# First attention of a four-layer convolution kernel: undivided exponentials go to the values, their sums come from TensorE, VectorE divides the attended values

## The chip, the cores and the metric

The kernel runs on the 8 cores of one Trainium2 chip. Each core computes one half (28 rows) of one of four images; the cores exchange nothing. The metric is the device time of the slowest core, in microseconds.

## The reference, cut to what matters

Four layers of convolutions run one after the other on images of 32 channels and 56x56 pixels. The change touches the first step of the first layer, an attention within windows of 7x7 pixels:

```python
Qw = to_win(conv(xp, wq))          # windows x 16 channels x 49 tokens
Kw = to_win(conv(xp, wk))
Vw = to_win(conv(xp, wv))
attn = softmax(einsum('bci,bcj->bij', Qw, Kw) * 16 ** -0.5, axis=-1)
ow = einsum('bij,bcj->bci', attn, Vw)
out = bn(conv(from_windows(ow), wo), go, bo, 1e-05)
```

What comes after it (a second, gated attention, depthwise convolutions, three residual steps, a near attention over nine neighbours, a piecewise quadratic activation) takes the output of this step, directly or through the layers between.

## The kernel before, in words

The program is written by hand for each engine: each engine runs its own list of instructions in order, and semaphores hold an instruction back until another engine's result is there. Nothing reorders anything.

A core has 64 windows. They are held in four quarters of 16 windows, 32 channels of each quarter on 32 partitions. The attention works on them in `GROUPS` = 4 groups of 16 windows (4 window columns in each of the 4 quarters). A group's scores lie in two PSUM banks as 8 slots (`SLOTS`) of 49 tokens (`TOK`) over 113 partitions (`TALL`: one window on partitions 0 to 48, one on 64 to 112), with 16 columns of values behind each slot (`KVW` = 65).

For each group, in this order:

- **TensorE, `scores`** (L551 to L569): four products of 260 columns. The scores of group 3 reuse the banks of group 0 and wait until these are read (L559 to L561).
- **VectorE** (L1039 to L1061): the row maximum (L1045), scores less the maximum (L1049), and after the exponential the row sum (L1036), its reciprocal (L1058: 8 numbers on each partition) and the product of the two (L1060). The loop is skewed: the sum, the reciprocal and the product of a group come after the maximum or the difference of the next one.
- **ScalarE** (L1385 to L1407): the exponential (L1389), four copies of the values out of PSUM (L1394), the copy of the turned probabilities out of PSUM (L1400), the copy of the attended values out of PSUM (L1405).
- **TensorE, `turn_probs`** (L571 to L580): four transposes of 113 columns, once the product of L1060 has signalled `p_ready`. Two PSUM banks (2 and 3) take turns.
- **TensorE, `attend`** (L582 to L597): eight products of 49 columns into bank 6 (`ATTEND_BANK`), once the turned probabilities are in SBUF (`t_ev`) and the group before has left the bank (`pv_ev`).

The order on TensorE (L599 to L635) is: scores 0 to 3, turn 0, attend 0, turn 1, turn 2, attend 1, turn 3, attend 2, the first half of the output projection for two quarters (`project_out(0, 0)`), attend 3, the rest of the projection. Ahead of each turn stand idle products on zeros (`TURN_IDLE` = 2, 2, 6, 2), which compute nothing. `project_out(h, 1)` waits until all four groups have left the attend bank (L609). VectorE adds the projection to the image (L1069, `map_a`), and the gate convolution on TensorE (L645) reads that.

Of the kernel before, what the change touches and what calls it, by code (L numbers as in the profile page):

```python
# [22 lines left out]
ALU = mybir.AluOpType  # L23
ACT = mybir.ActivationFunctionType
AX = mybir.AxisListType
# [3 lines left out]
MID, WIN = CH // 2, 7  # L29
# [12 lines left out]
TOK = WIN * WIN  # L42
GROUPS = NWIN // 4
SLOTS = 2 * QUARTERS
SCORE_BANKS = [4, 6, 0, 4]
TURN_BANKS, ATTEND_BANK = [2, 3], 6
KVW = TOK + MID
TALL = 64 + TOK
KVC = 8 * TOK
# [53 lines left out]
SPREADS_BEFORE = [[4], [5], [6, 7, 8], [], [], []]  # L103
SLOPE = 0.2
EPS = 1e-5
TURN_IDLE = [2, 2, 6, 2]
IDLE = 256


# [87 lines left out]
def program(nc, d):  # L197
    ctx = ExitStack()
    with ctx:
        def sb(name, shape, dt=F32):  # L200
            return ctx.enter_context(nc.sbuf_tensor(name, shape, dt))
# [4 lines left out]
        psum = ctx.enter_context(nc.psum_tensor("psum", [128, 8, 512], F32))  # L206
# [4 lines left out]
        for pk, parts in PACKS.items():  # L211
            t = pack_sb[pk] = sb("w_" + pk, [128, sum(parts.values())])
# [40 lines left out]
        sx = sb("scores", [128, GROUPS, SLOTS, 64])  # L253
        srow = sb("score_rows", [128, GROUPS, 3, SLOTS])
        at_sb = sb("probs_turned", [128, GROUPS, SLOTS // 2, TALL])
        vb_sb = sb("values", [128, GROUPS, SLOTS // 2, 2, 64])
        ow = sb("attended", [128, 2 * QW * 2])

# [122 lines left out]
        def copies_needed(t):  # L383
# [5 lines left out]
        names = """in_qk in_wv in_xw0 in_xw1 in_ident in_vec in_xp in_tab in_ones in_fix  # L389
            zero_first zero_g zero_kv zero_kv_pool zero_sx zero_maps  # L390
            g_mm g_sb kv_mm kv_act kv_dve kv_v scaled xb kb_wide
            s_mm s_max s_sub s_exp s_v s_sum s_rec p_ready t_mm t_ev pv_mm pv_ev
            wo_mm x1_ready wt_mm gt_raw gt_in gt_step gt_sub gt_exp   gt_ready gt_tr gt_ev
            wp_mm wp_act x1_pairs
            prep_mm zero_qk2 prep_sb prep_done d23_w identb
# [9 lines left out]
        S = {n: sem(n) for n in names + ["in_" + pk for pk in PACKS]}  # L405
# [111 lines left out]
        def _(pe):  # L517
# [15 lines left out]
            def idle(n, bk):  # L533


                for _ in range(n):
                    nc.tensor.matmul(psum[:, bk, 0:IDLE], zeros[:, 0:128], zeros[:, :], start=True, stop=True)  # L537
# [32 lines left out]

            def turn_probs(g):  # L571

                pe.wait_ge(S["p_ready"], g + 1)
                if g >= 2:
                    pe.wait_ge(S["t_ev"], g - 1)
                for n in range(SLOTS // 2):
                    mm = nc.tensor.transpose(psum[:, TURN_BANKS[g % 2], n * TALL:(n + 1) * TALL],
                                             sx[0:TALL, g, 2 * n:2 * n + 2, :].rearrange("p s t -> p (s t)"),
                                             ident[0:TALL, 0:TALL])
                mm.then_inc(S["t_mm"], 1)  # L580

            def attend(g):  # L582

                pe.wait_ge(S["t_ev"], g + 1)
                if g == 0:
                    pe.wait_ge(S["s_v"], 8)
                    pe.wait_ge(S["s_sub"], 2)
                else:
                    pe.wait_ge(S["s_v"], 4 * (g + 1))
                    pe.wait_ge(S["pv_ev"], g)  # L590
                for k2 in range(2):
                    for h, pair in ((h, pair) for h in range(2) for pair in range(2)):
                        n, c0 = 2 * k2 + pair, (2 * k2 + h) * TOK
                        mm = nc.tensor.matmul(psum[64 * pair:64 * pair + 64, ATTEND_BANK, c0:c0 + TOK],
                                              vb_sb[0:TALL, g, n, h, :], at_sb[0:TALL, g, n, 64 * h:64 * h + TOK],
                                              start=True, stop=True, skip_group_check=True)
                mm.then_inc(S["pv_mm"], 1)  # L597

# [24 lines left out]
            for i in range(GROUPS + 1):  # L623
                if i == 1:
                    attend(0)
                if i < GROUPS:
                    idle(TURN_IDLE[i], 3 if i == 0 else 7)
                    turn_probs(i)
                if i >= 2:
                    if i == GROUPS:  # L630
                        project_out(0, 0)
                    attend(i - 1)
# [8 lines left out]
            for o in range(9):  # L641
                dr, dc = o // 3 - 1, o % 3 - 1
                for b in range(QUARTERS):
                    r = 1 + dr + QROWS * b
                    mm = nc.tensor.matmul(psum[32 * b:32 * b + 32, 2, 0:QW], wt[:, o, :],  # L645
                                          PA[:, r:r + QROWS, 1 + dc:1 + dc + HALF],
                                          start=(o == 0), stop=(o == 8), skip_group_check=True)
# [132 lines left out]
            for k, (r0, nr) in enumerate(C1_CHUNKS):  # L780
                h = r0 // CROWS
# [228 lines left out]
        def _(dve):  # L1010
# [9 lines left out]
            for b in range(QUARTERS):  # L1020
                q = slice(32 * b, 32 * b + 32)
                nc.vector.tensor_copy(G[q, q], psum[q, 7, 0:32]).then_inc(S["g_sb"], 1)
            dve.wait_ge(S["zero_kv"], 2)
            dve.wait_ge(S["zero_kv_pool"], 2)
            for k in range(2):
# [5 lines left out]
                                          ).then_inc(S["kv_dve"], 1)  # L1031


            def row_sums(g):
                dve.wait_ge(S["s_exp"], g + 1)
                nc.vector.tensor_reduce(srow[0:TALL, g, 1, :], sx[0:TALL, g, :, 0:TOK], AX.X, ALU.add  # L1036
                                        ).then_inc(S["s_sum"], 1)

            for i in range(GROUPS + 1):  # L1039
                if i < GROUPS:  # L1040
                    bk = SCORE_BANKS[i]
                    sv = psum[0:TALL, bk:bk + 2, 0:4 * KVW].rearrange("p n (s c) -> p n s c", c=KVW)
                    mx = srow[0:TALL, i, 0, :]
                    dve.wait_ge(S["s_mm"], i + 1)
                    nc.vector.tensor_reduce(mx, sv[:, :, :, 0:TOK], AX.X, ALU.max).then_inc(S["s_max"], 1)  # L1045
                    if i >= 1:
                        row_sums(i - 1)
                    dve.wait_ge(S["s_max"], i + 1)
                    nc.vector.tensor_tensor(sx[0:TALL, i, :, 0:TOK].rearrange("p (n s) t -> p n s t", n=2),  # L1049
                                            sv[:, :, :, 0:TOK], mx.rearrange("p (n s) -> p n s", n=2).unsqueeze(3)  # L1050
                                            .to_broadcast([TALL, 2, 4, TOK]), ALU.subtract).then_inc(S["s_sub"], 1)
                if i == GROUPS:
                    row_sums(i - 1)
                if i >= 1:
                    g = i - 1
                    pr = sx[0:TALL, g, :, 0:TOK]
                    dve.wait_ge(S["s_sum"], g + 1)
                    nc.vector.reciprocal(srow[0:TALL, g, 2, :], srow[0:TALL, g, 1, :]).then_inc(S["s_rec"], 1)  # L1058
                    dve.wait_ge(S["s_rec"], g + 1)
                    nc.vector.tensor_tensor(pr, pr, srow[0:TALL, g, 2, :].unsqueeze(2)  # L1060
                                            .to_broadcast([TALL, SLOTS, TOK]), ALU.mult).then_inc(S["p_ready"], 1)  # L1061


            dve.wait_ge(S["xb"], 1)
# [44 lines left out]
            for k, (first, n) in enumerate(two_chunks(GATE_SPLIT, PAIRS)):  # L1109
# [7 lines left out]
                m = n - n // 3  # L1117
# [235 lines left out]
        def _(act):  # L1353
# [27 lines left out]


            act.wait_ge(S["zero_sx"], 3)
            owv = ow[:, :].rearrange("p (y r x c) -> p y x r c", y=2, r=WIN, x=8)
            for i in range(GROUPS + 2):  # L1385
                if i < GROUPS:
                    act.wait_ge(S["s_sub"], i + 1)
                    t = sx[0:TALL, i, :, 0:TOK]
                    nc.scalar.activation(t, t, ACT.Exp, scale=MID ** -0.5).then_inc(S["s_exp"], 1)  # L1389
                    bk = SCORE_BANKS[i]  # L1390
                    for h in range(2):
                        svh = psum[64 * h:64 * h + TOK, bk:bk + 2, 0:4 * KVW].rearrange("p n (s c) -> p n s c", c=KVW)
                        for odd in range(2):
                            nc.scalar.copy(vb_sb[64 * odd:64 * odd + TOK, i, :, h, 32 * odd:32 * odd + MID]  # L1394
                                           .rearrange("p (n s) m -> p n s m", n=2),
                                           svh[:, :, odd::2, TOK:KVW]).then_inc(S["s_v"], 1)
                if 1 <= i < GROUPS + 1:
                    g = i - 1
                    act.wait_ge(S["t_mm"], g + 1)
                    nc.scalar.copy(at_sb[:, g].rearrange("p n t -> p (n t)"), psum[:, TURN_BANKS[g % 2], 0:4 * TALL]  # L1400
                                   ).then_inc(S["t_ev"], 1)
                if i >= 2:
                    g2 = i - 2
                    act.wait_ge(S["pv_mm"], g2 + 1)
                    nc.scalar.copy(owv[:, g2 // 2, 4 * (g2 % 2):4 * (g2 % 2) + 4],  # L1405
                                   psum[:, ATTEND_BANK, 0:4 * TOK].rearrange("p (x r c) -> p x r c", x=4, r=WIN)
                                   ).then_inc(S["pv_ev"], 1)  # L1407


            act.wait_ge(S["wt_mm"], 1)  # L1410
# [369 lines left out]
```

## Time and profile before

| | us |
|---|---|
| median of 3 runs | 149.0 (148.62 to 149.08) |
| profiled execution, its own time | 148.92 |
| its span on the slowest core (core 0) | 146.8 |
| spans of the 8 cores | 145.0 to 146.8 |
| TensorE busy in the span | 126.8 (86%) |
| VectorE busy | 85.9 (59%) |
| ScalarE busy | 71.6 (49%) |
| GpSimd busy | 33.5 (23%) |

The span runs from the first to the last instruction of the core; the execution's own time is 2.1 us longer. Times in the trace are counted from the span's start. Instructions that follow each other on VectorE can overlap by a little in the trace, since one is still writing while the next one reads.

### The profile page before, as it was taken

How to read it: one execution, taken by the hardware profiler on the slowest of the kernel's cores; microseconds unless marked ns; L12 is line 12 of the kernel's file. 1: busy time of each engine (PE TensorE's matmuls, PEld its weight loads, DVE VectorE, ACT ScalarE, POOL GpSimd, SP SyncE). 2: the span in 40 equal slices, each digit the busy share in tenths (PEclk: the TensorE clock that was granted, in tenths of full speed). 3: DMA queues.
4: the chain of work that ended last, by engine and by line, in shares of the span. 5: the costliest groups of instructions: out<-in, count | busy, mean ns of one | idle time of the engine just before them, and what ended most of it. 6: DMA issues, size and time to landing. Idle time of an engine off the chain costs nothing.

```text
span 146.8 us, 3401 instructions; the slowest of 8 cores (145.0 to 146.8 us)
## 1 busy us (share of the span) xinstructions
PE 126.8 (86%) x1423; PEld 68.1 (46%) x1423; DVE 85.9 (59%) x197; ACT 71.6 (49%) x144; POOL 33.5 (23%) x48
## 2 busy tenths in 40 slices
PE   6985898997979699999989599998998897885791
PEld 4554676663334344454458474244354573322240
DVE  5399903349500576859753516835947835777951
ACT  4648830355364798758654457423007209915300
POOL 8619500000000000000016003404544006940300
PEclk9999999999999999999999999999999999999999
DMA  4799930000000000000000000000000000282001
GB/s 120 165 270 294 336 106 4 4 0 4 0 4 0 0 0 0 0 0 4 0 0 4 0 4 0 0 4 0 0 0 0 4 2 0 59 147 71 4 0 55
DMA packets 4510, 6.13 MB, mean 42 GB/s; under 512 B 768, under 2 KB 3344, under 8 KB 4496
## 3 DMA queue, kind: packets, MB, share of 16 engines
q1 hardware_dynamic: 4320, 5.91, 14.8%
q8 instruction: 11, 0.18, 0.5%
q10 hardware_dynamic: 176, 0.02, 0.1%
q14 instruction: 3, 0.02, 0.0%
HBM read 5.52 MB, written 0.40 MB: 40 GB/s over the span
## 4 chain that ended last, share of the span: by engine, by line
PE 57%; DVE 22%; ACT 7%; issue 4%; DMA 4%; SPq 2%; POOL 1%; DVEq 0%; ACTq 0%
PE psum L707 23%; DVE reached L1295 4%; PE psum L525 4%; DVE near_products L1229 3%; PE psum L926 3%; DMA weighted<-scratch 3%; PE psum L786 2%; PE psum L645 2%; PE psum L537 2%; PE psum L531 2%; SPq L431 2%; PE psum L875 2%; DMA qk_weights<-qk 1%; POOL weighted L494 1%; DVE weighted L1265 1%
## 5 line engine op out<-in xcount | busy, mean ns | idle before, releaser
L707 PE MATMUL psum<-keys_and_wv_then_pairs,w_w 128*64 128x392 f32 (+4 forms) x144 | 25.5, 506 | 1.3 <-DVE keys_and_wv_then_pairs L1147 1.1
L707 PEld LDWEIGHTS psum<-keys_and_wv_then_pairs,w_w 128*64 128x64 f32 x144 | 11.6, 135 | 14.5 <-issue 11.6
L926 PE MATMUL psum<-reached,act_tables 128*32 128x392 f16 (+2 forms) x288 | 14.4, 308 | 4.2 <-DVE reached L1295 4.1
L470 POOL COPY map_c<-keys_and_wv_then_pairs 32x392 f32<-32x392 f32 (+1 forms) x8 | 3.0, 371 | 60.3 <-DVE keys_and_wv_then_pairs L1184 59.8
L537 PE MATMUL psum<-idle_zeros 128*128 128x256 bf16 x91 | 14.5, 296 | 1.0 <-DVE table_warmer L1012 1.0
L537 PEld LDWEIGHTS psum<-idle_zeros 128*128 128x128 bf16 x91 | 8.3, 105 | 5.7 <-issue 3.1
L926 PEld LDWEIGHTS psum<-reached,act_tables 128*32 128x32 f16 x288 | 5.8, 95 | 10.8 <-DVE reached L1295 6.8
L707 PE MATMUL psum<-keys_and_wv_then_pairs,w_dw 128*64 128x336 f32 (+2 forms) x48 | 8.6, 506 | 2.2 <-DVE keys_and_wv_then_pairs L1118 1.1
L1540 ACT ACTIVATE argument<-psum,vectors 128x392 f16<-128x392 f32 (+2 forms) x6 | 3.0, 532 | 14.8 <-PE psum L896 8.5
L504 POOL TENSOR_SCALAR above_first_break<-argument 128x392 f16<-128x392 f16 (+2 forms) x6 | 7.0, 1186 | 12.7 <-ACT argument L1540 12.7
L1170 DVE TENSOR_SCALAR keys_and_wv_then_pairs<-psum,vectors 64x392 f32<-64x392 f32 (+5 forms) x15 | 8.2, 548 | 2.3 <-PE psum L707 2.2
L1470 ACT ACTIVATE keys_and_wv_then_pairs<-psum,vectors 64x392 f32<-64x392 f32 (+5 forms) x15 | 7.8, 517 | 2.9 <-PE psum L707 2.7
L1484 ACT ACTIVATE keys_and_wv_then_pairs<-psum 64x392 f32<-64x392 f32 (+5 forms) x15 | 6.5, 435 | 4.4 <-PE psum L707 4.2
L1360 ACT ACT_TABLE_LOAD x5 | 6.4, 1283 | 1.7 <-PEq L1763 1.6
L1295 DVE TENSOR_SCALAR reached<-argument_copies,vectors 128x1568 f16<-128x1568 f16 (+2 forms) x12 | 7.0, 639 | 0.4
L1186 DVE TENSOR_SCALAR keys_and_wv_then_pairs<-psum 64x392 f32<-64x392 f32 (+3 forms) x10 | 5.0, 500 | 3.4 <-PE psum L707 3.3
L707 PEld LDWEIGHTS psum<-keys_and_wv_then_pairs,w_dw 128*64 128x64 f32 x48 | 3.9, 136 | 6.2 <-issue 5.3
L1560 ACT ACTIVATE reached<-weighted,vectors 128x1568 f16<-128x1568 f16 x2 | 3.2, 1606 | 5.0 <-DMA weighted<-scratch 3.8
L1560 ACT ACTIVATE reached<-argument_copies,vectors 128x1568 f16<-128x1568 f16 (+2 forms) x4 | 5.2, 1299 | 0.8 <-DVE argument_copies L1287 0.7
L875 PE MATMUL psum<-weighted,w_c 128*128 128x420 f32 x12 | 5.1, 533 | 0.2 <-POOL weighted L494 0.2
L786 PE MATMUL psum<-keys_and_wv_then_pairs,w_c 128*32 128x112 f32 (+1 forms) x144 | 4.8, 285 | 0.4 <-DVE keys_and_wv_then_pairs L1184 0.4
L1295 DVE TENSOR_SCALAR reached<-weighted,vectors 128x1568 f16<-128x1568 f16 x6 | 4.2, 750 | 1.6 <-DMA weighted<-scratch 1.6
(196 smaller groups left out, 231.2 us busy)
## 6 DMA issues: line engine op xcount, KB each, us to landing
weighted<-scratch SPq DMA_DIRECT2D x8, 98.0 KB, 3.2
w_l<-pack_l SPq DMA_DIRECT2D x1, 576.0 KB, 10.0
w_dw<-pack_dw SPq DMA_DIRECT2D x2, 256.0 KB, 9.4
w_gate<-pack_gate SPq DMA_DIRECT2D x1, 464.0 KB, 8.6
x_windows<-xw SPq DMA_DIRECT2D x2, 196.0 KB, 2.8
x_parity<-xp SPq DMA_DIRECT2D x1, 392.0 KB, 5.5
near_products<-xq SPq DMA_DIRECT2D x1, 392.0 KB, 7.3
w_w<-pack_w SPq DMA_DIRECT2D x2, 192.0 KB, 9.1
```

Of the source, the lines that this page charges most:

```text
L504: nc.gpsimd.tensor_scalar(above[:, u, 0:n], xh[:, u, 0:n], BREAKS[0], None, ALU.is_ge).then_inc(S["above"], 1)
L537: nc.tensor.matmul(psum[:, bk, 0:IDLE], zeros[:, 0:128], zeros[:, :], start=True, stop=True)
L707: mm = nc.tensor.matmul(psum[MAIN[h], bk, 0:n * SIDE], w[:, x, h, :], maps[h][:, span(h, first, n, entries), x:x + SIDE], start=(x == 0 an ...
L786: mm = nc.tensor.matmul(psum[32 * j:32 * j + 32, C1_BANKS[k], 0:nr * HALF], c1_w[:, x, h, 32 * (1 - p):32 * (1 - p) + 32], X[h][:, r:r + n ...
L875: nc.tensor.matmul(psum[:, 6, 0:XW], W["v"], weighted[:, n, :], start=(n == V_ORDER[0]), stop=(n == V_ORDER[-1]), skip_group_check=True).t ...
L926: mm = nc.tensor.matmul(psum[32 * j:32 * j + 32, bk, 0:n], tab[:, coef, s, :], masks[:, u % 2, s, j, 0:n], start=(s == 0), stop=(coef == 0 ...
L1170: op = nc.vector.tensor_scalar(dst, src, bias, 0.0, ALU.add, ALU.max)
L1295: nc.vector.tensor_scalar(masks[:, u % 2, s, :, 0:n], argument_copies(u), vcol(f"t{s}"), None, ALU.is_ge).then_inc(S["mask_set"], 1)
L1360: nc.scalar.activation(warm[:, :], warm[:, :], func)
L1470: op = nc.scalar.activation(dst, src, ACT.Relu, bias=bias)
L1484: op = nc.scalar.activation(dst, src, ACT.Relu if step == STEPS - 1 else ACT.Identity, scale=1.0 / STEPS)
L1560: nc.scalar.activation(masks[:, u % 2, DVE_SETS, :, 0:n], argument_copies(u), ACT.Sign, bias=vcol(f"t{DVE_SETS}")).then_inc(S["sign_set"], 1)
```

## The change

The exponentials are no longer divided before they are turned: TensorE turns them as soon as ScalarE has made them. Beside the eight products with the values, TensorE makes four products of 98 columns of the same turned exponentials with a block of ones (`slot_ones`), so that the sum of each token lands on the partitions and in the layout of its attended values, in the next 196 columns of the same bank. VectorE takes the reciprocal of those 128x196 sums and multiplies the attended values by it on their way from PSUM to SBUF. VectorE also copies the turned exponentials out of PSUM; ScalarE keeps the exponentials and the copies of the values. The attended values alternate between banks 6 and 7. The order on VectorE is written out. The idle products ahead of turns 2 and 3 are gone.

```diff
-TURN_BANKS, ATTEND_BANK = [2, 3], 6
+TURN_BANKS, ATTEND_BANKS = [2, 3], [6, 7]
-TURN_IDLE = [2, 2, 6, 2]
+TURN_IDLE = [2, 2]
+        slot_ones = sb("slot_ones", [128, 64])
+        inverse = sb("inverse_sums", [128, 2, 4 * TOK])
 # turn_probs(g), TensorE
-                pe.wait_ge(S["p_ready"], g + 1)
+                pe.wait_ge(S["s_exp"], g + 1)
 # attend(g), TensorE
                 if g == 0:
+                    pe.wait_ge(S["slot_ones"], 3)
                     pe.wait_ge(S["s_v"], 8)
                     pe.wait_ge(S["s_sub"], 2)
                 else:
                     pe.wait_ge(S["s_v"], 4 * (g + 1))
-                    pe.wait_ge(S["pv_ev"], g)
+                if g >= 2:
+                    pe.wait_ge(S["pv_ev"], g - 1)
+                bk = ATTEND_BANKS[g % 2]
...
+                for pair in range(2):
+                    sums = psum[64 * pair:64 * pair + 64, bk, 4 * TOK:8 * TOK].rearrange("p (k h t) -> p k h t", k=2, h=2)
+                    turned = at_sb[0:TALL, g, pair::2, :].rearrange("p k t -> p k t")
+                    for h in range(2):
+                        mm = nc.tensor.matmul(sums[:, :, h, :], slot_ones[0:TALL, :], turned[:, :, 64 * h:64 * h + TOK],
                                               start=True, stop=True, skip_group_check=True)
 # order on TensorE
-                    idle(TURN_IDLE[i], 3 if i == 0 else 7)
+                    if i < 2:
+                        idle(TURN_IDLE[i], TURN_BANKS[i])
 # VectorE, ahead of the first copies of keys
+            nc.vector.memset(slot_ones[:, :], 0.0).then_inc(S["slot_ones"], 1)
+            dve.wait_ge(S["slot_ones"], 1)
+            for n in range(2):
+                nc.vector.memset(slot_ones[64 * n:64 * n + TOK, 32 * n:32 * n + 32], 1.0).then_inc(S["slot_ones"], 1)
 # VectorE, the loop over the groups: row_sums, L1058 and L1060 are gone
+            def shifted_scores(i):
...
+                nc.vector.tensor_reduce(mx, sv[:, :, :, 0:TOK], AX.X, ALU.max).then_inc(S["s_max"], 1)
...
+                nc.vector.tensor_tensor(sx[0:TALL, i, :, 0:TOK].rearrange("p (n s) t -> p n s t", n=2),
...
+            def turned(g):
+                dve.wait_ge(S["t_mm"], g + 1)
+                nc.vector.tensor_copy(at_sb[:, g].rearrange("p n t -> p (n t)"), psum[:, TURN_BANKS[g % 2], 0:4 * TALL]
+                                      ).then_inc(S["t_ev"], 1)
+            def divided(g):
+                bk = ATTEND_BANKS[g % 2]
...
+                dve.wait_ge(S["pv_mm"], g + 1)
+                nc.vector.reciprocal(inverse[:, g % 2, :], psum[:, bk, 4 * TOK:8 * TOK]).then_inc(S["s_rec"], 1)
+                dve.wait_ge(S["s_rec"], g + 1)
+                nc.vector.tensor_tensor(owv[:, g // 2, 4 * (g % 2):4 * (g % 2) + 4], by_token(0),
+                                        inverse[:, g % 2, :].rearrange("p (x r c) -> p x r c", x=4, r=WIN), ALU.mult
+                                        ).then_inc(S["pv_ev"], 1)
+            shifted_scores(0)
+            shifted_scores(1)
+            turned(0)
+            shifted_scores(2)
+            turned(1)
+            shifted_scores(3)
+            divided(0)
+            turned(2)
+            divided(1)
+            turned(3)
+            divided(2)
+            divided(3)
 # ScalarE: the copies of L1400 and L1405 are gone
+            for i in range(GROUPS):
+                exponentials(i)
+                values_out(i)
```

## Rows read from the trace of the kernel before

**Rows 1.** The page of the profile, its first line.
```profile
span 146.8 us, 3401 instructions; the slowest of 8 cores (145.0 to 146.8 us)
```

**Rows 2.** The chain that ended last, in order of time: start us, us, what.
```profile
16.34 0.58 DVE scores L1060
...
16.96 0.60 PE psum L577 x4
...
20.85 1.17 PE psum L618 x28
...
22.15 1.17 DVE map_a L1069 x2
```

**Rows 3.** The timeline of VectorE, 9 to 22.3 us: start us, us, what.
```profile
9.02 0.57 DVE L1045 TENSOR_REDUCE score_rows<-psum 113x8 f32<-113x392 f32 x1
9.62 0.57 DVE L1049 TENSOR_TENSOR scores<-psum,score_rows 113x392 f32<-113x392 f32 x1
10.10 0.56 DVE L1045 TENSOR_REDUCE score_rows<-psum 113x8 f32<-113x392 f32 x1
...
22.15 0.63 DVE L1069 SCALAR_TENSOR_TENSOR map_a<-psum,scaled_vectors,x_parity 128x392 f32<-128x392 f32 x1 [3.78 <-PE psum L618]
```

**Rows 4.** The timeline of ScalarE, 9 to 22.3 us.
```profile
10.28 0.54 ACT L1389 ACTIVATE scores<-scores 113x392 f32<-113x392 f32 x1 [1.47 <-DVE scores L1049]
10.84 0.90 ACT L1394 COPY values<-psum 49x64 f32<-49x64 f32 x4
...
20.88 0.34 ACT L1405 COPY attended<-psum 128x196 f32<-128x196 f32 x1 [0.85 <-PE psum L594]
```

**Rows 5.** VectorE's groups of instructions by line and shape: xcount | busy us, mean ns.
```profile
L1060 DVE TENSOR_TENSOR scores<-scores,score_rows 113x392 f32<-113x392 f32 x4 | 2.3, 584 | 0.1
L1036 DVE TENSOR_REDUCE score_rows<-scores 113x8 f32<-113x392 f32 x4 | 2.2, 555 | 0.3 <-ACT scores L1389 0.2
L1186 DVE TENSOR_SCALAR keys_and_wv_then_pairs<-psum 64x448 f32<-64x448 f32 x2 | 1.3, 627 | 1.2 <-PE psum L707 1.2
L1058 DVE RECIPROCAL score_rows<-score_rows 113x8 f32<-113x8 f32 x4 | 0.8, 194 | 0.0
L1301 DVE SCALAR_TENSOR_TENSOR a_times_x<-psum,argument 128x196 f16<-128x196 f32 x1 | 0.4, 363 | 0.2 <-PE psum L926 0.2
L1089 DVE RECIPROCAL gate_rows<-gate_rows 98x32 f32<-98x32 f32 x1 | 0.4, 353 | 0.0
L1249 DVE RECIPROCAL near_rows<-near_rows 84x20 f32<-84x20 f32 x1 | 0.3, 275 | 0.0
L1208 DVE RECIPROCAL norm<-norm 128x1 f32<-128x1 f32 x1 | 0.2, 164 | 0.3 <-ACT norm L1494 0.3
```

**Rows 6.** The timeline of TensorE, 9 to 24 us.
```profile
8.78 1.95 PE L565 MATMUL psum<-keys_and_wv_then_pairs,x_windows 128*64 128x260 f32 x16
11.89 1.10 PE L565 MATMUL psum<-keys_and_wv_then_pairs,x_windows 128*64 128x260 f32 x8 [1.16 <-ACT values L1394]
12.92 0.39 PE L537 MATMUL psum<-idle_zeros 128*128 128x256 bf16 x2
13.15 0.55 PE L577 MATMUL psum<-ident_sb,scores 113*128 113x113 f32 x4
14.32 0.67 PE L594 MATMUL psum<-probs_turned,values 113*64 113x49 f32 x16 [0.62 <-ACT probs_turned L1400]
14.93 0.39 PE L537 MATMUL psum<-idle_zeros 128*128 128x256 bf16 x2
15.16 0.55 PE L577 MATMUL psum<-ident_sb,scores 113*128 113x113 f32 x4
```

**Rows 7.** Windows, core 0, then core 3: us, busy of each engine, granted clock, DMA.
```profile
10.70:14.20 3.50, 1.84 (x15) 1.13 (x14) 3.29 (x8) 2.78 (x12) 3.50 (x5) 1.00 0.98 291
...
143.00:146.50 3.50, 0.27 (x1) 0.00 (x0) 0.63 (x1) 0.00 (x0) 0.00 (x0) 0.83 0.15 57
```

**Rows 8.** The timeline, all engines: the gate convolution.
```profile
23.37 3.19 PE L645 MATMUL psum<-map_a,w_gate 128*32 128x196 f32 x72 [0.43 <-DVE map_a L1069]
```

More of the change, by code:

```diff
@@ L391, in program @@
             g_mm g_sb kv_mm kv_act kv_dve kv_v scaled xb kb_wide
-            s_mm s_max s_sub s_exp s_v s_sum s_rec p_ready t_mm t_ev pv_mm pv_ev
+            s_mm s_max s_sub s_exp s_v s_rec slot_ones t_mm t_ev pv_mm pv_ev
             wo_mm x1_ready wt_mm gt_raw gt_in gt_step gt_sub gt_exp   gt_ready gt_tr gt_ev
@@ L593, in attend @@
                         n, c0 = 2 * k2 + pair, (2 * k2 + h) * TOK
-                        mm = nc.tensor.matmul(psum[64 * pair:64 * pair + 64, ATTEND_BANK, c0:c0 + TOK],
+                        mm = nc.tensor.matmul(psum[64 * pair:64 * pair + 64, bk, c0:c0 + TOK],
                                               vb_sb[0:TALL, g, n, h, :], at_sb[0:TALL, g, n, 64 * h:64 * h + TOK],
+                                              start=True, stop=True, skip_group_check=True)
+                for pair in range(2):
[3 more added lines that the diff above has]
+                        mm = nc.tensor.matmul(sums[:, :, h, :], slot_ones[0:TALL, :], turned[:, :, 64 * h:64 * h + TOK],
                                               start=True, stop=True, skip_group_check=True)
@@ L1031, in _ @@
                                           ).then_inc(S["kv_dve"], 1)
[L1034 to L1061, printed above, removed]
@@ new lines, in _ @@
+            owv = ow[:, :].rearrange("p (y r x c) -> p y x r c", y=2, r=WIN, x=8)
+            def shifted_scores(i):
+                bk = SCORE_BANKS[i]
+                sv = psum[0:TALL, bk:bk + 2, 0:4 * KVW].rearrange("p n (s c) -> p n s c", c=KVW)
+                mx = srow[0:TALL, i, 0, :]
+                dve.wait_ge(S["s_mm"], i + 1)
+                nc.vector.tensor_reduce(mx, sv[:, :, :, 0:TOK], AX.X, ALU.max).then_inc(S["s_max"], 1)
+                dve.wait_ge(S["s_max"], i + 1)
+                nc.vector.tensor_tensor(sx[0:TALL, i, :, 0:TOK].rearrange("p (n s) t -> p n s t", n=2),
+                                        sv[:, :, :, 0:TOK], mx.rearrange("p (n s) -> p n s", n=2).unsqueeze(3)
+                                        .to_broadcast([TALL, 2, 4, TOK]), ALU.subtract).then_inc(S["s_sub"], 1)
@@ new lines, in turned, with by_token @@
+            def turned(g):
[4 more added lines that the diff above has]
+                bk = ATTEND_BANKS[g % 2]
+                def by_token(x):
+                    return psum[:, bk, x * TOK:(x + 4) * TOK].rearrange("p (x r c) -> p x r c", x=4, r=WIN)
+                dve.wait_ge(S["pv_mm"], g + 1)
[4 more added lines that the diff above has]
+                                        ).then_inc(S["pv_ev"], 1)
@@ L1383, in _ @@
             act.wait_ge(S["zero_sx"], 3)
[L1384 to L1407, printed above, removed]
@@ new lines, in exponentials, with values_out @@
+            def exponentials(i):
+                act.wait_ge(S["s_sub"], i + 1)
+                t = sx[0:TALL, i, :, 0:TOK]
+                nc.scalar.activation(t, t, ACT.Exp, scale=MID ** -0.5).then_inc(S["s_exp"], 1)
+            def values_out(i):
+                bk = SCORE_BANKS[i]
+                for h in range(2):
+                    svh = psum[64 * h:64 * h + TOK, bk:bk + 2, 0:4 * KVW].rearrange("p n (s c) -> p n s c", c=KVW)
+                    for odd in range(2):
+                        nc.scalar.copy(vb_sb[64 * odd:64 * odd + TOK, i, :, h, 32 * odd:32 * odd + MID]
+                                       .rearrange("p (n s) m -> p n s m", n=2),
+                                       svh[:, :, odd::2, TOK:KVW]).then_inc(S["s_v"], 1)
```

## The prediction

> **What bounds the kernel now.** I read the page first: a span of 146.8 us [rows 1] against the execution's own 148.92. My sum is made against 148.92; the median of the runs shown is 149.0, so the two can be taken as one. Next I read the chain of waits between 9 and 24 us. It goes through VectorE up to the end of the last-but-one product of exponentials and reciprocals at 16.92, then stays on TensorE (turn 2, attend 1, turn 3, attend 2, half a projection, attend 3, the rest of it) until VectorE writes the map at 22.15 [rows 2]. So this stage is first bound by VectorE, then by TensorE's list. VectorE waits 3.78 us ahead of 22.15 [rows 3]: at the end it has time left, ahead of 17 us it has none. ScalarE's last copy of attended values starts at 20.88 and ends at **21.22** [rows 4]; `project_out(h, 1)` waits for it, and the map follows 0.93 us behind. Everything later in the kernel reads that map, directly or not. So the change is worth what it does to this one moment, 21.22, the fourth `pv_ev`.
>
> **What leaves.** Per group VectorE loses a row sum (555 ns), a reciprocal of 8 numbers (194) and a product (584) [rows 5]. ScalarE loses the turned copy and the attended copy; it is not on the new path, as shown below. The idle products ahead of turns 2 and 3 go; they lie in front of TensorE's work and cost nothing where it waits anyway.
>
> **What comes.** Five prices.
>
> (a) *The reciprocal.* It no longer has 8 numbers on a partition but 196. Four rows give its price: 1 number 164 ns, 8 numbers 194, 20 numbers 275, 32 numbers 353 [rows 5]. From 20 to 32 that is 78/12 = 6.5 ns for each number, from 8 to 20 81/12 = 6.75. 196 numbers: 353 + 164 x 6.5 = 1419, with 6.75 1460; I take **1.44 us**, four times 5.8 us. The lower end is that a long reciprocal streams like any other pass: 0.36, the price of the 128x196 product from PSUM [rows 5]. I stay with the slope, since four rows lie on it and none speaks for the other end. These rows read SBUF, the new one reads PSUM; I put up to 0.1 us each on that.
> The Trainium skill (VectorE: DVE Perf Modes, "First, the fixed hardware budget") says that the reciprocal is an iterative divide with a repeat count of 8. With the 0.96 GHz of that page's specifications this would be 8.3 ns a number, an estimate, against 6.5 to 6.75 in the rows; by it each of the four would take 0.3 us more and the result would be 1.2 us higher.
>
> (b) *The product after it.* 128x196 with an operand in PSUM: 0.36 us [rows 5]. It must wait for the reciprocal: an operation that needs the one before it starts 0.03 us after its end (9.02 + 0.57, then 9.62), one that doesn't starts 0.09 before its end (9.62 + 0.57 = 10.19, but 10.10) [rows 3].
>
> (c) *The turned copy on VectorE*, 128x452 from PSUM: 0.63, by the 64x448 row [rows 5].
>
> (d) *The sums on TensorE*, four products of 98 columns. The scores give the price of columns: four products of 260 in 1.10 us at most, two at a time on the two halves of the array [rows 6], so 1.10/520 = 2.1 ns a column at most. The order is twice on the lower half, then twice on the upper, so at best only the middle two overlap: three turns of 98 x 1.7 to 2.1 ns = 0.5 to 0.6 us; bounds 0.3 (all in pairs) and 0.8 (none). I take 0.50, on top of 0.61 for the eight products (14.32 to 14.93, where the next work starts) [rows 6].
>
> (e) *The three fills of `slot_ones`* come before the copies of keys, some microseconds ahead of the first maximum at 9.02 [rows 3], where VectorE waits for the key product; nothing.
>
> **The new order, step by step.** Scores 3 starts at 11.89 because of the values of group 0 on ScalarE [rows 6]; that stays as it is, since exponential 0 (10.28) and its four copies (10.84 to 11.74) stay [rows 4]. So turn 0 stays at 13.15 to 13.70 [rows 6], though its exponentials were ready at 10.82. The earlier release buys nothing here.
>
> VectorE, with (b)'s spacing:
> - difference 1 ends at 11.27. Then `turned(0)` is next in its list and waits for turn 0 until 13.74: **2.5 us idle**, with scores 2 lying ready behind it since 10.73 [rows 6].
> - copy 0: 13.74 to 14.37. Maximum 2 14.28, difference 2 14.88 to 15.45.
> - TensorE: attend 0 from 14.40, 0.61 + 0.50, two idle products (0.23) [rows 6], turn 1 at 15.74 to 16.29. VectorE waits for it.
> - copy 1: 16.33 to 16.96. Maximum 3 16.87, difference 3 17.47 to 18.04.
> - reciprocal 0 17.95 to 19.39, product to 19.78; copy 2 from 19.69; reciprocal 1 20.23 to 21.67, product to 22.06; copy 3 21.97 to 22.60; reciprocal 2 22.51 to 23.95, product to 24.34; reciprocal 3 24.25 to 25.69, product 25.72 to **26.08**.
>
> From 16.33 on VectorE never waits. The others are in time: turn 2 (16.85) for copy 2 (19.69); attend 1 (from 17.01, done 18.15) for reciprocal 1; exponential 3 (18.62) and turn 3 (19.24) for copy 3; attend 2 (20.37 to 21.5) for reciprocal 2; half a projection at 22.1, attend 3 (22.7 to 23.85) for reciprocal 3, with 0.4 us to spare. ScalarE works until about 19.5 and holds back nobody.
>
> **Sum.** The fourth `pv_ev` comes at 26.08 instead of 21.22: +4.86 us. Two halves of the projection and the map follow at the same distance as now. 148.92 + 4.86 = **153.8 us**. So VectorE becomes the bound of the stage, with 5.8 us of reciprocals where 0.8 stood. About 0.3% of this time, 0.5 us, is what a measurement can tell from no change.
>
> **Rival 1: TensorE's clock falls.** In the new order TensorE is busy 1.7 of the 3.45 us from 19.25 to 22.7, and it waits for some 1.6 us ahead of 26.1. The emptiest stretch ahead of the last matmuls that I found in the trace of before at the full 2.4 GHz had 1.84 of 3.5 us busy; at the very end, with 0.27 of 3.5, core 3 was granted 0.83, so part of that stretch was at 1.2 GHz [rows 7]. Mine lies just under what kept the clock. If it falls before 26 us, the projection (1.17) [rows 2] and the gate convolution (3.19) [rows 8] are stretched, at worst to twice their time: 0 to +4.4, taken as half, +2.2: **156.0 us**. Against it: the share is close to a stretch that kept the clock, and short matmuls are spread over it.
> The Trainium skill (TensorE: Matmul & The Clock Gate, "What's actually happening") has the clock throttled by default and released by activity, and removing idle products speaks against this change by it.
>
> **Rival 2: the long reciprocal streams**, at 0.36 us. Then reciprocal 0 and its product end at 18.70, copy 2 runs 18.61 to 19.24, copy 3 19.81 to 20.44; attend 2 19.29 to 20.4, half a projection to 20.95, attend 3 to 22.05, and the last division ends at 22.84: +1.62, **150.5 us**. TensorE's list is then the bound, longer by the sums and started later by copy 0. Nothing in the rows speaks for it.
>
> **Rival 3: not slower, since a later wait absorbs the delay.** Its place is the map at 22.15 or the work just behind it: if something other than the projection (a weight transfer, GpSimd's fills) released it, up to that slack would be free. The price of the delay would fall from 4.86 to nothing at a slack of 4.4 us or more: **149.0 us**. Against it: VectorE waited 3.78 us for the projection alone [rows 3], the gate convolution then waited for the map [rows 8], and both are on the chain.
>
> **Numbers.** Main case 0.75, rival 1 0.16, rival 2 0.05, rival 3 with anything I've not seen 0.04. The main case alone reaches from 153.0 (copies at the 0.54 of ScalarE's kind of pass, sums in pairs) to 155.1 (a reciprocal from PSUM dearer, a slope of 8 ns). The range must take in most of rival 1: 152.7 to 156.8. Slower by over 0.3%: main case, rivals 1 and 2, 0.95 after rounding down; within 0.3% 0.03; faster 0.02.
>
> **What the changed profile would show.** A RECIPROCAL group of four with 128x196 at about 1.44 us, 5.8 us busy; VectorE idle about 2.5 us ahead of the first turned copy at 13.74, about 0.9 ahead of the second, then without a gap until about 26.1; the map at about 27.0 instead of 22.15; attends of 1.1 to 1.2 us; from the map on the same distances as before. A reciprocal of 0.4 us proves rival 2; a granted clock under 1.00 between 22 and 30 us, with a gate convolution of over 3.2 us, proves rival 1. If the map comes at 27 and the end doesn't move, rival 3 holds. I am wrong altogether if VectorE doesn't take `turned(0)` as a wall for what stands behind it.

## The result and the profile after

The changed kernel takes 155.13 us (median of 4 runs, 154.75 to 155.49); the kernel before took 149.0 beside it. Now and then an execution falls in a slower state of the chip, whatever the kernel (one of the kernel before took 161.23 us so), and such runs are left out of every ratio and of the medians given here. The ratio is 1.041, with a 95% interval of 1.038 to 1.044: slower by some 6.1 us. I had forecast 153.8, with 152.7 to 156.8.

First the cores of the changed kernel: span, and mean granted TensorE clock.

```profile
core 0: 153.6 us, clock 0.965
...
core 2: 149.7 us, clock 0.989
...
core 7: 152.1 us, clock 0.964
```

Before, all cores but one had 1.000. So beside VectorE's longer list something happened to the clock. VectorE's timeline on core 0 shows the first part (start us, duration us, instruction, idle before it):

```profile
10.23 0.57 DVE L1057 TENSOR_REDUCE score_rows<-psum 113x8 f32<-113x392 f32 x1 [0.68 <-PE psum L567]
...
11.90 0.57 DVE L1059 TENSOR_TENSOR scores<-psum,score_rows 113x392 f32<-113x392 f32 x1
14.95 0.63 DVE L1065 COPY probs_turned<-psum 128x452 f32<-128x452 f32 x1 [2.48 <-PE psum L579]
...
17.45 0.63 DVE L1065 COPY probs_turned<-psum 128x452 f32<-128x452 f32 x1 [0.80 <-PE psum L579]
...
19.07 1.37 DVE L1075 RECIPROCAL inverse_sums<-psum 128x196 f32<-128x196 f32 x1
20.47 0.36 DVE L1077 TENSOR_TENSOR attended<-psum,inverse_sums 128x196 f32<-128x196 f32 x1
20.75 0.62 DVE L1065 COPY probs_turned<-psum 128x452 f32<-128x452 f32 x1
...
25.68 1.38 DVE L1075 RECIPROCAL inverse_sums<-psum 128x196 f32<-128x196 f32 x1 [0.41 <-PE psum L606]
27.10 0.36 DVE L1077 TENSOR_TENSOR attended<-psum,inverse_sums 128x196 f32<-128x196 f32 x1
28.74 1.26 DVE L1100 SCALAR_TENSOR_TENSOR map_a<-psum,scaled_vectors,x_parity 128x392 f32<-128x392 f32 x2 [1.28 <-PE psum L629]
```

These lines answer to [rows 3, 4]. Read them against turn 0, which starts at 14.36 on this core (13.15 in [rows 6]; this core began its maxima 1.2 us later in this execution, other cores did not). Each new reciprocal takes 1.37 us, copy 0 has 2.48 us of idle time ahead of it, copy 1 0.80, and between 17.45 and the end of the third division there is no gap. The 0.41 us ahead of the fourth reciprocal is TensorE's attend 3, which the second part below has made late; with the clock held it is not there (e2). The map stands 14.38 us behind turn 0, where it stood 9.00 behind it.

The second part is in the windows of the same core (busy us of PE, PEld, DVE, ACT, POOL, then the granted clock, the share of the transfer engines and GB/s):

```profile
16.00:20.00 4.00, 3.17 (x56) 2.55 (x52) 3.14 (x6) 2.14 (x8) 1.29 (x2) 1.00 0.80 270
20.00:24.00 4.00, 2.29 (x48) 1.59 (x47) 3.93 (x7) 0.60 (x3) 0.00 (x0) 0.93 0.00 1
24.00:28.00 4.00, 2.93 (x51) 2.33 (x55) 2.98 (x4) 0.00 (x0) 0.00 (x0) 0.50 0.00 0
28.00:32.00 4.00, 4.00 (x58) 2.48 (x52) 1.35 (x3) 0.00 (x0) 0.00 (x0) 0.50 0.02 4
32.00:36.00 4.00, 3.98 (x64) 2.24 (x57) 0.00 (x0) 0.32 (x1) 0.00 (x0) 0.79 0.00 0
```

From about 23.5 us TensorE runs at 1.2 GHz on this core, and it comes back to 2.4 GHz only inside the gate convolution. On the others it falls between 19.9 and 23.3 us, and it stays low for 3.4 to 10.2 us. TensorE's timeline shows the price:

```profile
21.93 0.56 PE L606 MATMUL psum<-probs_turned,slot_ones 113*64 113x98 f32 x8
...
24.72 0.92 PE L606 MATMUL psum<-probs_turned,slot_ones 113*64 113x98 f32 x8
...
27.60 1.72 PE L629 MATMUL psum<-attended,w_gate 128*32 128x84 f32 x32 [1.07 <-DVE attended L1077]
...
30.23 4.88 PE L657 MATMUL psum<-map_a,w_gate 128*32 128x196 f32 x72
```

The same eight records of sums take 0.56 us and then 0.92, and the gate convolution 4.88 us against 3.19 in [rows 8].

Since cores start up to a microsecond apart, I compare distances between events, the median of the 8 cores of each profile. The events are the starts of turn 0, of the map and of the gate's row maximum, and the end of the span; the numbers are read from each core's timeline.

| kernel | turn 0 to map | map to gate maximum | gate maximum to end |
|---|---|---|---|
| before | 9.00 | 5.32 | 118.65 (117.43 to 119.33) |
| changed | 14.60 | 6.13 (5.32 to 7.28) | 117.58 (117.36 to 118.40) |

So the attention costs 5.6 us more, the gate convolution 0.8, and 1.1 us is given back later; with starts 0.2 us earlier that makes 5.1; the medians of the spans (146.6 and 152.05) are 5.4 apart, since medians of parts do not add up exactly. The measured 6.1 goes by the slowest core.

### The profile page after: what moved, and what is told of

It is laid out like the page before. It is cut to its first block, busy times and chain, and to the rows that moved or that the text cites. A ratio compares the mean times of both kernels' runs of the same rounds, so it can differ in the third digit from the quotient of the medians.

```text
span 153.6 us, 3445 instructions; the slowest of 8 cores (149.7 to 153.6 us)
## 1 busy us (share of the span) xinstructions
PE 131.8 (86%) x1447; PEld 71.1 (46%) x1447; DVE 90.6 (59%) x200; ACT 68.8 (45%) x136; POOL 33.6 (22%) x48
## 2 busy tenths in 40 slices
DMA packets 4510, 6.13 MB, mean 40 GB/s; under 512 B 768, under 2 KB 3344, under 8 KB 4496
## 4 chain that ended last, share of the span: by engine, by line
PE 59%; DVE 22%; ACT 8%; issue 5%; DMA 2%; POOL 1%; DVEq 0%; ACTq 0%
PE psum L719 22%; DVE reached L1326 6%; PE psum L527 4%; PE psum L657 3%; PE psum L938 3%; DVE near_products L1260 3%; PE psum L539 3%; PE psum L798 2%; PE psum L567 2%; DMA qk_weights<-qk 2%; DVE inverse_sums L1075 2%; PE psum L533 2%; PE psum L629 2%; PE psum L887 2%; PE psum L599 2%
## 5 line engine op out<-in xcount | busy, mean ns | idle before, releaser
L539 PE MATMUL psum<-idle_zeros 128*128 128x256 bf16 x83 | 13.7, 305 | 1.0 <-DVE table_warmer L1024 1.0
L539 PEld LDWEIGHTS psum<-idle_zeros 128*128 128x128 bf16 x83 | 7.7, 107 | 5.9 <-issue 3.3
L1075 DVE RECIPROCAL inverse_sums<-psum 128x196 f32<-128x196 f32 x4 | 5.5, 1375 | 0.4 <-PE psum L606 0.4
L567 PE MATMUL psum<-keys_and_wv_then_pairs,x_windows 128*64 128x260 f32 x32 | 4.6, 434 | 1.2 <-ACT values L1426 1.1
```

The source lines that it names most:

```text
L567: mm = nc.tensor.matmul(psum[64 * h:64 * h + 64, SCORE_BANKS[i] + k2, 0:QUARTERS * KVW] .rearrange("p (b c) -> p b c", b=QUARTERS), xwin[: ...
L1075: nc.vector.reciprocal(inverse[:, g % 2, :], psum[:, bk, 4 * TOK:8 * TOK]).then_inc(S["s_rec"], 1)
```

## The experiments

Eleven kernels ran. Times are medians, ratios are against the kernel before on the same chip at the same time, which took 149.6 us beside all of them but e8, and 150.0 there. The changed kernel was not run again beside them, so I compare with its 155.1 (ratio 1.041), taken where the kernel before took 149.0: a gain over it is some 0.7 us larger by the ratios than by the times. Where tenths matter I go by the distances in the traces.

**e1_stream: the four reciprocals become copies.**

```diff
-                nc.vector.reciprocal(inverse[:, g % 2, :], psum[:, bk, 4 * TOK:8 * TOK]).then_inc(S["s_rec"], 1)
+                nc.vector.tensor_copy(inverse[:, g % 2, :], psum[:, bk, 4 * TOK:8 * TOK]).then_inc(S["s_rec"], 1)
```

> The changed kernel with its four reciprocals of 128x196 replaced by copies of the same shape (the output is then scaled by the sums instead of divided by them; all else stays). If the reciprocals are the cost (1.37 us each on VectorE in the profile after, against about 0.36 for a pass of that shape): four times 1.0 us less VectorE work, of which my schedule gives back about 3 (the last division ends near 22.8 instead of 25.8 to 26.1), so 150.5 to 152.5 us, and still slower than before, since turn 0 and the copy behind it keep their places. If the added TensorE work or the clock were the cost, it would stay above 154.

This kernel does not divide: the attended values are multiplied by the sums. 149.94 us, ratio 1.003 (1.001 to 1.006). The turn-to-map distance falls from 14.60 to 10.35 us, and the granted clock is 1.00 on all cores. In VectorE's timeline of core 4:

```profile
21.73 0.36 DVE L1075 COPY inverse_sums<-psum 128x196 f32<-128x196 f32 x1
22.12 0.36 DVE L1077 TENSOR_TENSOR attended<-psum,inverse_sums 128x196 f32<-128x196 f32 x1
23.25 0.36 DVE L1075 COPY inverse_sums<-psum 128x196 f32<-128x196 f32 x1 [0.77 <-PE psum L606]
```

A pass of that shape takes 0.36 us, and now VectorE waits for TensorE. With the long reciprocals nearly the whole loss is gone, the clock's part too, since TensorE no longer waits so long for them. What is left in the stage, 10.35 - 9.00 = 1.35 us, appears in the runs as only 0.3% (0.3 to 0.45 us); the time was below my range for it, and the tail does not explain that (118.53 against 118.65). The profiled execution was the slowest of the ten; by the cores' spans in all runs e1 is 0.8 us longer than the kernel before. The rest stays open.

**e2_fillers: idle products in TensorE's waits.**

```diff
-TURN_IDLE = [2, 2]
+TURN_IDLE = [2, 2, 2, 5]
-                    if i < 2:
-                        idle(TURN_IDLE[i], TURN_BANKS[i])
+                    idle(TURN_IDLE[i], TURN_BANKS[i % 2])
                 if i >= 2:
+                    if i == 3:
+                        pe.wait_ge(S["s_sub"], 3)
+                        pe.wait_ge(S["s_v"], 12)
+                        idle(10, 0)
                     if i == GROUPS:
+                        idle(6, 0)
                         project_out(0, 0)
                     attend(i - 1)
             project_out(1, 0)
+            idle(12, 0)
```

> The changed kernel with idle products on TensorE put into its waits: 2 and 5 ahead of turns 2 and 3, 10 ahead of attend 2, 6 ahead of the first half projection, 12 ahead of the last one. If the clock is the second cost: granted clock 1.00 from 16 to 36 us, the gate convolution back from 4.9 to 3.2 us, the projection shorter, the end about 2 us earlier, 153.0 to 153.6 us. If the clock costs nothing on the path, no change: 155.1, or more where the idle products are late.

153.13 us, ratio 1.023 (1.019 to 1.026): 2.0 us faster than the changed kernel, by products that compute nothing. The windows of core 4:

```profile
20.00:24.00 4.00, 4.00 (x76) 3.11 (x75) 3.93 (x7) 0.34 (x2) 0.00 (x0) 1.00 0.05 17
24.00:28.00 4.00, 3.61 (x74) 2.74 (x71) 3.01 (x5) 0.00 (x0) 0.00 (x0) 1.00 0.02 4
```

The clock stays at 2.4 GHz on every core. VectorE's timeline of the same core has no wait between turned copy 1 and the last division:

```profile
17.17 0.63 DVE L1070 COPY probs_turned<-psum 128x452 f32<-128x452 f32 x1 [0.79 <-PE psum L579]
...
24.92 1.37 DVE L1080 RECIPROCAL inverse_sums<-psum 128x196 f32<-128x196 f32 x1
```

Turn to map is 13.52, map to gate maximum 5.31. That splits the loss: 13.52 - 9.00 = 4.52 us is VectorE's list, and (14.60 - 13.52) + (6.13 - 5.31) = 1.9 us is the clock. And 13.52 - 10.35 = 3.17 us is what the four reciprocals cost at an undisturbed clock, of their 4 x 1.01 us above a plain pass (e1 has no such idle products, but they delay nothing that VectorE waits for in e2).

**e3_stream_fillers: both edits.**

> Both edits of the two kernels before in one (copies instead of reciprocals, and the idle products). If the two costs are separate and are all there is but the order of the queue: 150.0 to 151.0 us, 1 to 2 us over the kernel before. If there is a third cost: above 151.5. If nothing else is left: 149.0.

152.75 us, ratio 1.020 (1.016 to 1.024): a miss, and all expectations named the wrong thing. Turn to map is 13.05, longer than e1's 10.35. Once the reciprocals are gone TensorE has no waits to fill: on core 3, 10 idle products stand from 19.56 until attend 2 at 20.75, and 12 from 24.56 until the projection at 25.97. They were sized to e2's waits and are in the way here. The run says nothing about a third cost.

**e4_order: two moves in VectorE's list.**

```diff
             shifted_scores(1)
-            turned(0)
             shifted_scores(2)
-            turned(1)
+            turned(0)
             shifted_scores(3)
             divided(0)
+            turned(1)
             turned(2)
```

> The changed kernel with VectorE's list in another order: scores 2 are shifted ahead of the first turned copy, and division 0 comes ahead of turned copy 1. VectorE's wait of 2.5 us ahead of the first turned copy then shrinks to about 1.4 us. My schedule ends the last division near 24.7 instead of 25.8: about 1.1 us faster than the changed kernel, 154.0 us, if the clock behaves as in it. If the head of the queue costs nothing because reciprocals bound the stage anyway: 155.1.

153.13 us, ratio 1.020 (1.016 to 1.025), 2.0 us faster rather than 1.1. Turn to map is 12.47. Against e2 (same work, undisturbed clock) that is 1.05 us, which is the order; the rest is that five of the eight cores kept their clock through the gate convolution (5.31) in this profile, where in the changed kernel only one did. Those five kept it although TensorE was busy for only 1.56 to 1.58 us of the emptiest 3.5 us around the last division; on the other three it fell behind 1.67 to 1.69 us of 3.5. So how empty a stretch is does not alone decide whether the clock falls.

**e5_turn0_early: turn 0 ahead of scores 3.**

```diff
             for i in range(GROUPS):
+                if i == GROUPS - 1:
+                    pe.wait_ge(S["in_ident"], 16)
+                    turn_probs(0)
                 scores(i)
-            pe.wait_ge(S["in_ident"], 16)
```

> The changed kernel with one edit on TensorE: turn 0 stands ahead of scores 3, in the wait for the values of group 0, instead of behind them. VectorE's first turned copy can then come right behind difference 1, and everything behind it in VectorE's list up to 1.2 to 2 us earlier. If the wait at the head of VectorE's queue is part of the cost: the map 1.2 to 2 us earlier than in the changed kernel, 153.3 to 154 us (the clock may fall as in it). If the reciprocals alone bound the stage: 155.1.

153.98 us, ratio 1.031 (1.026 to 1.035), 1.1 us faster than the changed kernel. VectorE's wait ahead of copy 0 falls from 2.48 to 0.32 us, but the one ahead of copy 1 grows from 0.80 to 1.99, since turn 1 comes behind attend 0, which waits for scores 3 and the values. From the first maximum to the map it is 17.5 us instead of 18.7. The clock still falls (0.963 to 0.989).

**e6_sums_twice: the products of the sums issued twice.**

```diff
-                for pair in range(2):
+                for pair in (0, 1, 0, 1):
                     sums = psum[...]
```

> The changed kernel with the four products for the sums issued twice in each attend (same results). Each set takes 0.49 us on TensorE by the profile. If my schedule is right, only the set ahead of turn 1 and the last one lie on the path: 0.5 us later at turn 1, and the last one partly; but TensorE is busier, so the clock may hold: 154.3 to 156.0. If the sums on TensorE were a main cost: 4 x 0.49 more, 157 us.

153.84 us, ratio 1.030 (1.025 to 1.036): 1.3 us **faster** than the changed kernel, with twice the products for the sums, and below the 154.3 to 156.0 that I had named. Turn to map is 13.89, that is 0.37 more than e2's 13.52, and map to gate maximum 5.32. TensorE's timeline on core 5:

```profile
24.16 0.92 PE L606 MATMUL psum<-probs_turned,slot_ones 113*64 113x98 f32 x16
25.01 0.60 PE L629 MATMUL psum<-attended,w_gate 128*32 128x112 f32 x16
27.08 1.04 PE L629 MATMUL psum<-attended,w_gate 128*32 128x84 f32 x32 [1.47 <-DVE attended L1077]
```

The additional set takes 0.36 us each time, and only the one ahead of turn 1 shows in turn to map; it keeps the clock near 1.00 on all cores (0.996 to 1.000). So the sums on TensorE are a few tenths of the loss; that TensorE has too little to do between them is more.

**e7_order_fillers: e4's order with e2's idle products.**

> The changed kernel with both repairs that left its arithmetic alone: VectorE's order of e4_order and the idle products of e2_fillers. Separately each gave 2.0 us. If e4_order's gain was partly that its clock held longer, they overlap: 1.1 for the order and 2.0 for the clock, 152.0 us; if they add up, 151.1. Either way above the kernel before, since the four reciprocals stay.

154.17 us, ratio 1.030 (1.027 to 1.034): another miss of mine. Turn to map is 13.96. The clock holds, but in the new order attends 2 and 3 come when TensorE is through with its idle products instead of when VectorE is ready, as the waits in VectorE's timeline of core 0 show:

```profile
22.71 1.38 DVE L1080 RECIPROCAL inverse_sums<-psum 128x196 f32<-128x196 f32 x1 [0.81 <-PE psum L606]
...
25.00 1.38 DVE L1080 RECIPROCAL inverse_sums<-psum 128x196 f32<-128x196 f32 x1 [0.51 <-PE psum L606]
```

**e8_order_fitted_fillers: e4's order, with the idle products where e4's trace has waits.**

```diff
                 if i >= 2:
+                    if i == 2:
+                        pe.wait_ge(S["s_sub"], 3)
+                        pe.wait_ge(S["s_v"], 12)
+                        idle(8, 0)
...
             project_out(1, 0)
+            idle(12, 0)
```

> e7_order_fillers with its idle products moved to where TensorE waits in e4_order's trace: 8 ahead of attend 1 (it waited 1.3 us there) and 12 ahead of the last half of the projection (1.8 us), none elsewhere. In e7 attends 2 and 3 ended 0.4 to 0.8 us too late for VectorE, so its idle products were in the way. If that is all: the clock holds as in e7, the map comes about 12.5 us behind turn 0 as on e4's undisturbed cores instead of 13.96, 152.2 to 152.8 us. If the clock was not the reason for e4's slow cores: as e4 or worse, 153.1 and up.

152.56 us, ratio 1.017 (1.014 to 1.021). Turn to map is 12.45 on all eight cores, the clock 0.997 to 1.000. This is the best I found of the change's own arithmetic, and it is still 2.5 us slower than the kernel before, with the four long reciprocals still in VectorE's list.

**g1_spread_inverse: the same idea without long reciprocals.** Row sums and reciprocals as in the kernel before; TensorE spreads them over the channels. `SPREAD_TO` = [7, 3, 0, 1] are banks that are free at that time. Turn 0 goes ahead of scores 3 as in e5, turn 1 ahead of attend 0, ScalarE makes turned copy 1, and no idle products stand ahead of the turns.

```diff
 # attend(g), TensorE, in place of the products with slot_ones
+                pe.wait_ge(S["s_rec"], 2 * g + 2)
+                columns = ident[0:TALL, :].rearrange("p (h t) -> p h t", h=2)[:, :, 0:TOK]
+                for k2 in range(2):
+                    for q in range(4):
+                        slot, c0 = 4 * k2 + q, 2 * k2 * TOK
+                        mm = nc.tensor.matmul(psum[32 * q:32 * q + 32, SPREAD_TO[g], c0:c0 + 2 * TOK]
+                                              .rearrange("p (h t) -> p h t", h=2),
+                                              srow[0:TALL, g, 2, slot:slot + 1].to_broadcast([TALL, 32]),
+                                              columns, start=True, stop=True, skip_group_check=True)
 # ScalarE
+                nc.scalar.copy(inverse[:, g % 2, :], psum[:, SPREAD_TO[g], 0:4 * TOK]).then_inc(S["act_ev"], 1)
 # VectorE: sums and reciprocals of 8 numbers, then only the product of 128x196
+                nc.vector.tensor_reduce(srow[0:TALL, g, 1, :], sx[0:TALL, g, :, 0:TOK], AX.X, ALU.add
...
+                nc.vector.reciprocal(srow[0:TALL, g, 2, :], srow[0:TALL, g, 1, :]).then_inc(S["s_rec"], 1)
```

> Another way to the same result: row sums and reciprocals stay as in the kernel before (8 numbers on a partition, 0.19 us), undivided exponentials are turned, TensorE spreads the reciprocals over the channels by products with the unit matrix, ScalarE copies them to SBUF and VectorE multiplies the attended values by them; turn 0 stands ahead of scores 3. VectorE then has 4 x (0.47 x 3 + 0.22 + 0.27) + 3 x 0.54 = 9.2 us of work from 9.0 and ends by 20.3; TensorE has about 7 us behind 13.0. If reciprocals and queue order are what made the change slow: the last division near 20.3 against 21.2 of the kernel before, 148.0 to 148.8 us where the kernel before takes 149.0. If undivided exponentials cost something else: over 149.5.

150.09 us, ratio 1.003 (1.000 to 1.006), not the gain I expected. From the first maximum to the map the cores need 12.9 to 14.9 us (13.1 before), and they differ for one reason. TensorE's timeline of core 6:

```profile
20.19 0.67 PE L619 MATMUL psum<-probs_turned,values 113*64 113x49 f32 x15
22.62 0.26 PE L619 MATMUL psum<-probs_turned,values 113*64 113x49 f32 x1 [1.76 <-issue]
22.85 2.36 PE L645 MATMUL psum<-attended,w_gate 128*32 128x112 f32 x48
```

The last of the sixteen records of attend 3 stands alone, 1.76 us late, with nothing that it waits for; on core 0 it is 0.21 us late, on the others 0.4 to 1.8. It is always the same instruction, on an otherwise full TensorE, and on the two worst cores the clock falls behind it.

**g2_weights_later and h1_before_weights_later: the late weights wait.** One edit on SyncE's queue, made to g1 and to the kernel before.

```diff
             for pk in PACKS:
+                if pk == "w1":
+                    sp.wait_ge(S["wo_mm"], 2)
                 sp.dma_start(pack_sb[pk][:, :], d["pack_" + pk]).then_inc(S["in_" + pk], 16)
```

> g1_spread_inverse with one edit on SyncE's queue: the transfers of the weights from w1 on (needed some 20 us later or more) wait until the first layer's projection is done, instead of being issued by 12 us. In g1 the last product of attend 3 waited 0.2 to 1.8 us for nothing that the profile shows (issue), with the 16 transfer queues full until then. If that wait is TensorE's own instructions, fetched behind the weights: the wait goes, all cores have the map at about 11.2 us behind turn 0 instead of 11.0 to 12.9, the clock holds, 148.0 to 148.8 where the kernel before takes 149.0 to 149.6. If the wait is something of TensorE's own: 150.2 as g1.

148.40 us, ratio **0.9925 (0.990 to 0.995)**, faster than both kernels. TensorE's timeline of core 0:

```profile
20.42 0.68 PE L621 MATMUL psum<-probs_turned,values 113*64 113x49 f32 x16
21.02 1.72 PE L647 MATMUL psum<-attended,w_gate 128*32 128x112 f32 x48
```

All sixteen records stand together. Turn to map is 10.52 to 10.55 us on all eight cores (turn 0 starts 1.95 behind the first maximum instead of 4.13, so from the first maximum it is 12.5 us against 13.1 before), better than the 11.2 that I had named.

> The kernel before with the same edit on SyncE's queue, nothing else. It shows no such wait in attend 3, so by the theory above it gains nothing in this stage: 149.0 to 149.6, same as before; if the transfers slow the start (loads of scores, keys), it gains some tenths, and these would have to be taken off g2's gain.

149.23 us, ratio 0.998 (0.995 to 1.001): no difference that can be told, as expected; g2 took 148.40 beside it. So at most a part of g2's 0.75% is the transfers themselves, and the interval of h1 leaves room for 0.5%.

## Why the prediction was right, and which step missed

- *The bound.* Right: the fourth `pv_ev` sets the time, VectorE becomes the bound from turned copy 1 on, and the gap ahead of copy 0 is 2.48 us (2.5 forecast), the one ahead of copy 1 0.80 (0.9). That VectorE never waits behind it holds where the clock holds (e2).
- *(a), the reciprocal.* Mechanism right, size a little high: 1.37 us by four rows against 1.44 by the slope. From 32 to 196 numbers it is (1375 - 353)/164 = 6.2 ns a number. Reading PSUM added nothing that can be seen. The estimate by the Trainium skill (VectorE: DVE Perf Modes, "First, the fixed hardware budget") was 8.3 ns; the measurement decides, and it does not agree in size, though the direction (a reciprocal is not streamed) does. Rival 2 is excluded by the rows, and e1 shows what it would have given.
- *(b), (c), (d).* 0.36, 0.62 to 0.63 and 0.49 us for the sums (16.14 to 16.63), as taken. Turn 0 was held by scores 3, not by its exponentials, as said; e5 shows that moving it is worth 1.1 us, with the clock fallen in both kernels.
- *The sum.* +4.86 forecast. With the clock held (e2) it is +4.52; 0.28 of the difference is the four reciprocals.
- *The step that missed: the clock.* I took the clock at 2.4 GHz in the likeliest case and gave its fall (rival 1) 0.16. It fell on every core. Its price, +2.2 forecast, is 1.9 by the distances, 2.0 by the time of e2 and 2.7 by its ratio. So what came was the main case plus rival 1, and the 153.8 is 1.3 too low for that reason; the range held the time only since it reached over rival 1, not because the main sum was right to the end. I had worked out that TensorE would be busy 1.7 of 3.45 us, with the emptiest stretch ahead of the tail that had kept the clock at 1.84 of 3.5 [rows 7]. The changed trace of core 0 has 1.67 of 3.5 us from 19.25 to 22.75, just as worked out, and the clock is at 1.2 GHz from about 23.5. On cores 1, 2, 5 and 6 it fell earlier, at 19.9 to 20.4 us, ahead of most of that stretch and behind 3.5 us with 1.67 to 1.91 busy. A stretch emptier than any that I knew to be safe deserved more than a one in six chance; but five cores of e4 kept 2.4 GHz over an emptier one (1.56 to 1.58 of 3.5), so which stretch takes the clock down stays open. The rule cited from the Trainium skill (TensorE: Matmul & The Clock Gate, "What's actually happening"), activity releases the throttle, agrees: e2 and e6 keep 2.4 GHz by more products alone.
- *What the sum leaves out.* 148.9 + 4.5 + 1.9 = 155.3 agrees with 155.1, but in part by luck: the tail gave back 1.1 us between the profiles, and the time goes by the slowest core and not by the median one, which works the other way. In the kernel before, core 0 waits for the transfers through memory near the end (VectorE's timeline):

```profile
132.85 1.70 DVE L1295 TENSOR_SCALAR reached<-weighted,vectors 128x1568 f16<-128x1568 f16 x3 [1.57 <-DMA weighted<-scratch]
```

  The same instruction of the changed kernel, at 139.88 on core 0, has no such wait. Before, seven of the eight cores wait there, 0.69 to 1.57 us; in the changed kernel three do, 0.17 to 0.64. Without these waits the distance from the gate maximum to the end is 117.4 to 117.8 us on every core of both kernels. So the 1.1 us is this wait, and a little of rival 3 holds, at a place that I had not named. The wait differs by up to 1.6 us between cores of one execution, so how much of it a later map takes away each time stays open.

## What to carry to other kernels

Ahead of moving a division behind a product, count the numbers on each partition: a reciprocal's price goes by them (6.2 to 6.8 ns each here), and 8 became 196, since each sum now stood beside each attended value. When an edit makes another engine the bound, ask what TensorE does meanwhile: its waits can take the clock down, and then useless products, in the waits and no longer than them, are worth more than their time. And where an engine's full list gets earlier, look for waits on nothing ahead of a single instruction: the transfers in flight at that moment may be what holds it.

## What the runs showed of the hardware that I had not expected

Issuing the sums twice made the kernel 1.3 us faster (e6), since it kept TensorE at 2.4 GHz.

In g1 one instruction of TensorE came 0.2 to 1.8 us late, without a wait on any engine, as the transfers of weights for much later ran out; with those weights issued later (g2) the delay was gone on all eight cores. The runs show that the transfers cause it. That the late thing is the engine's own instructions, fetched on the same transfer engines, is the likely reading, and the traces speak for it. The page of the profile lists a queue of kind "instruction". On the eight cores of g1 it moves a packet at 18.3 to 20.2 us, while the weights still come in, and the late instruction starts 2.2 to 2.9 us behind that packet on each; on core 7 the weights have landed by 20.0 and the instruction still comes at 21.56. In g2 the packet comes at 15.3 to 17.1, more than 3 us before attend 3 ends. No trace names the instructions that a packet carries.

An idle time that the profile puts down to "issue" need not be of this kind. The 0.67 us ahead of the first half of the projection in the changed kernel (TensorE on core 0) is a plain wait for the second division, which `project_out` asks for: it ends at 23.05, and the projection starts at 23.16.

```profile
22.69 0.36 DVE L1077 TENSOR_TENSOR attended<-psum,inverse_sums 128x196 f32<-128x196 f32 x1
23.16 0.74 PE L629 MATMUL psum<-attended,w_gate 128*32 128x112 f32 x16 [0.67 <-issue]
```
